# Attention on one core: another table of slots, two buffers for keys and queries, Newton steps on GpSimd

**Profile.** One profiled execution on the slowest core, in us unless ns is written; L12 is line 12 of the kernel. 1 busy time (PEld: TensorE's weight loads), 2 busy tenths in 40 slices (PEclk: granted clock), 3 DMA queues, 4 the chain that ended last, 5 costly groups with the idle time before them and its releaser, 6 DMA issues.

```text
span 1011.6 us, 13217 instructions
## 1 busy us (share of the span) xinstructions
PE 899.4 (89%) x5260; PEld 584.2 (58%) x5260; DVE 546.5 (54%) x1254; ACT 343.2 (34%) x578; POOL 112.6 (11%) x97
## 2 busy tenths in 40 slices
PE   3589898998989898775799899999999999999996
PEld 2345565655555555452577666666666666666664
DVE  2666656667667766651984253443535353535333
ACT  1337666667666766662352000000000000000000
POOL 1202010202020101001531000000101010101000
PEclk9778989999999998997899999999999999999999
DMA  5300100000000000000303310313121220303001
GB/s 162 112 27 1 27 1 27 1 27 1 28 1 2 1 2 1 1 1 10 122 1 85 93 32 4 68 34 68 34 63 40 42 60 12 89 1 68 1 21 62
DMA packets 20075, 36.22 MB, mean 36 GB/s; under 512 B 3577, under 2 KB 14457, under 8 KB 18985
## 3 DMA queue, kind: packets, MB, share of 16 engines
q1 hardware_dynamic: 19864, 34.28, 12.7%
q10 hardware_dynamic: 144, 1.05, 0.3%
HBM read 31.91 MB, written 3.41 MB: 35 GB/s over the span
## 4 chain that ended last, share of the span: by engine, by line
PE 41%; DVE 9%; issue 1%; DMA 1%; ACT 0%; SPq 0%; DVEq 0%
PE psum L1683 11%; PE psum L1725 10%; PE psum L1674 4%; PE psum L1706 3%; PE psum L1708 3%; PE psum L1714 3%; PE psum L1699 2%; DVE mu_w L1966 2%; PE psum L1656 2%; PE psum L1641 1%; PE psum L1666 1%; DVE xhi L1886 1%; DVE x L2003 1%; DVE hh L1992 1%; PE psum L1675 1%
## 5 line engine op out<-in xcount | busy, mean ns | idle before, releaser
L1093 ACT ACTIVATE s_PT<-psum 128x1024 f32<-128x1024 f32 x128 | 131.3, 1025 | 70.1 <-PE psum L937 69.7
L1861 ACT ACTIVATE sg<-psum 128x512 f32<-128x512 f32 x32 | 19.1, 597 | 396.0 <-PE psum L1708 396.0
L1725 PE MATMUL psum<-DW,hh 128*128 128x256 f32 x512 | 121.4, 380 | 5.1 <-DVE hh L1992 3.1
L1725 PEld LDWEIGHTS psum<-DW,hh 128*128 128x128 f32 x512 | 97.3, 191 | 31.8 <-issue 14.4
L2003 DVE SCALAR_TENSOR_TENSOR x<-psum,sums,x 128x256 f32<-128x256 f32 x128 | 56.0, 479 | 109.1 <-PE psum L1725 109.1
L1271 DVE TENSOR_REDUCE s_mx<-psum 128x2 f32<-128x514 f32 x128 | 87.9, 687 | 29.0 <-PE psum L951 28.0
L1272 DVE TENSOR_REDUCE s_mx<-psum 128x2 f32<-128x510 f32 x128 | 86.7, 678 | 0.0
L951 PE MATMUL psum<-s_KT,s_QX 49*128 49x512 f32 x256 | 67.0, 520 | 19.5 <-DVE s_mx L1272 18.5
L1978 DVE TENSOR_TENSOR aw<-psum,WB 128x512 f32<-128x512 f32 x32 | 22.1, 692 | 114.8 <-PE psum L1675 114.6
L1029 PE MATMUL psum<-s_PT,s_Vx 128*17 128x256 f32 x1280 | 80.1, 398 | 1.1 <-ACT s_PT L1093 1.1
L1008 PE MATMUL psum<-wkv,s_ctxT 128*128 128x512 f32 x160 | 77.0, 616 | 0.0
(11 more groups left out here) (191 smaller groups left out, 1437.7 us busy)
## 6 DMA issues: line engine op xcount, KB each, us to landing
WB<-w_dram SPq DMA_DIRECT2D x14, 512.0 KB
s_ctxT<-in_ctxT SPq DMA_DIRECT2D x8, 640.0 KB, 4.1
W<-in_w1T SPq DMA_DIRECT2D x8, 512.0 KB, 3.5
DW<-in_downT SPq DMA_DIRECT2D x8, 256.0 KB, 9.7
out<-x SPq DMA_DIRECT2D x4, 512.0 KB, 3.0
x<-in_x SPq DMA_DIRECT2D x1, 1536.0 KB, 10.9
wkv<-in_wkvT ACTq DMA_DIRECT2D x1, 1024.0 KB
MU<-in_muP SPq DMA_DIRECT2D x8, 128.0 KB, 4.2
```

Of the source, the lines that this page charges most:

```text
L1093: act.activation(PT[:, u % 8, :, :, :].rearrange("p a k n -> p (a k n)"), pair(1), ACT.Exp).then_inc(s_free, 1)
L1725: ins = pe.matmul(bank(OUT_Y)[:, (i % 2) * D:(i % 2 + 1) * D], hh[:, n % 2, k, i * P:(i + 1) * P], DW[n // NCH % 2][:, k, :], start=(k == ...
```

**Old kernel.**

| | before |
|---|---|
| time, median of three runs | 1017.98 us |
| the profiled execution: its time / its span | 1013.34 / 1011.6 us |
| TensorE (PE) busy, whole span | 899.4 us (89%) |
| VectorE (DVE) / ScalarE (ACT) / GpSimd (POOL) busy | 546.5 / 343.2 / 112.6 us |
| 480 to 1012 us, the experts: PE busy | 507.87 of 532 us |
| one small Newton operation on VectorE (L1235 to L1237) | 162 to 166 ns |
| GpSimd: scale and add of 128x256 (L890) / smallest fill | 570 / 99 ns |

**Task.**

```python
q = rms_norm(x @ Wq + bq, gq).reshape(b, -1, n, d)            # x is layernormed; n = 16 heads, d = 16
k = rms_norm(ctx_txt @ Wk + bk, gk).reshape(b, -1, n, d)
v = (ctx_txt @ Wv + bv).reshape(b, -1, n, d)
k_img = rms_norm(ctx_img @ Wk_img + bk_img, gk_img).reshape(b, -1, n, d)
v_img = (ctx_img @ Wv_img + bv_img).reshape(b, -1, n, d)
img_x = _attend(q, k_img, v_img)
txt_x = _attend(q, k, v, k_mask)
x = x + (txt_x + img_x).reshape(b, -1, n * d) @ Wo + bo
...
x = x + ffn(layernorm(x))
```

**Change tried.** The table of slots is another: at most two turnings or projections through the two banks fall into one slot, the division follows its turning by one or two slots ("div"), and the priming, the high parts of queries and those of keys have entries of their own. Priming is done tile by tile; the biased queries and keys (q, kf) have two buffers, so that the waits for their last reader are a batch older; VectorE makes only the first guess of the inverse root, and GpSimd does the three Newton steps as twelve operations and the scaling as a thirteenth, each linked to the one before. The high parts of the keys are two pieces of work, in slots of their own. Of the diff, only changed buffer declarations, semaphore names and buffer indices are left out.

```diff
@@ -762,9 +762,10 @@
 
 PERIOD = HEADS
 WHEN = dict(
-    xn=(-26,), q=(-22,), kv=(-20, -18, -16, -14), rms=(-13, -12), prime_q=(-10,), prime_k=(-9, -8),
-    kt=(-3, -2, 1, 2, 4, 6, 8, 9), qt1=(-3, 1, 4, 8), max=range(16), minus=(4, 8, 12, 16), qt2=(5, 9, 13, 17),
-    score=range(7, 23), pv=(11, 15, 19, 23), o=(12, 16, 20, 24), ot=(13, 17, 21, 25), att=(26,), wo=(28,), ln2=(30, 31))
+    xn=(-26,), q=(-24,), kv=(-22, -18, -16, -14), rms=(-12,), prime_q=(-10, -9), high_q=(-6,), prime_k=(-8, -7, -5, -5),
+    high_k=(-4, -2), kt=(-1, 0, 1, 4, 5, 6, 9, 11), qt1=(-3, 3, 4, 7), max=range(16), minus=(4, 8, 12, 16),
+    qt2=(5, 9, 13, 17), score=range(7, 23), pv=(11, 15, 19, 23), o=(12, 16, 20, 24), ot=(13, 17, 21, 25),
+    div=(15, 19, 23, 26), att=(27,), wo=(28,), ln2=(32, 33))
 FIRST, LAST = WHEN["xn"][0] - 1, PERIOD * (B - 1) + WHEN["wo"][0] + 1
 T_ORDER = ("qt2", "kt", "qt1", "xn", "q", "kv")
 T_BANKS, O_BANK, OT_BANK = (4, 5), 6, 7
@@ -801,7 +802,8 @@
         Vx = [sb(f"Vx_{j}", [P, S, HEADS, HD + 1]) for j in range(3)]
         PT = sb("PT", [P, 8, 2, 2, SQ])
         ctxT = [sb(f"ctxT_{j}", [P, S, 2, P]) for j in range(2)]
-        xn, xnT, q, kf = sb("xn", [P, QT, D]), sb("xnT", [P, 2, SQ]), sb("q", [P, QT, D]), sb("kf", [P, NT, D])
+        xn, xnT = sb("xn", [P, QT, D]), sb("xnT", [P, 2, SQ])
+        q, kf = [sb(f"q_{j}", [P, QT, D]) for j in range(2)], [sb(f"kf_{j}", [P, NT, D]) for j in range(2)]
         junk, Osb = sb("junk", [P, D]), sb("Osb", [P, 2 * SQ])
         att, attT = sb("att", [P, QT, D]), sb("attT", [P, 2, SQ])
...
@@ -897,31 +901,38 @@
                     xs = x1[:, b * QT:(b + 1) * QT, :]
                     pool.tensor_tensor(xs, xs, spread(bo2[:], 1, QT), ALU.add).then_inc(bo_done, 1)
 
+                def rms(b):
+                    pool.wait_ge(rms_seed, b + 1)
+                    for _ in range(3):
+                        cp.link(pool.tensor_tensor(tmp[:], ms[:], rs[:], ALU.mult))
+                        cp.link(pool.tensor_tensor(tmp[:], tmp[:], rs[:], ALU.mult))
+                        cp.link(pool.tensor_scalar(tmp[:], tmp[:], -0.5, 1.5, ALU.mult, ALU.add))
+                        cp.link(pool.tensor_tensor(rs[:], tmp[:], rs[:], ALU.mult))
+                    pool.tensor_scalar(rs[:, 0:QT], rs[:, 0:QT], float(HD) ** -0.5, None, ALU.mult).then_inc(rms_done, 1)
+
                 def low_queries(b):
                     Q = Qtok[b % 2]
                     pool.wait_ge(hiq_done, 2 * b + 1)
-                    pool.tensor_tensor(Q[:, :, :, 16:32], heads(q[:]), Q[:, :, :, 0:16], ALU.subtract).then_inc(qtok_done, 1)
+                    pool.tensor_tensor(Q[:, :, :, 16:32], heads(q[b % 2][:]), Q[:, :, :, 0:16], ALU.subtract).then_inc(qtok_done, 1)
 
                 def low_keys(b):
                     K = Ktok[b % 2]
                     pool.wait_ge(hik_done, 2 * b + 1)
-                    pool.tensor_tensor(K[:, :, :, 32:48], heads(kf[:]), K[:, :, :, 0:16], ALU.subtract).then_inc(ktok_done, 1)
+                    pool.tensor_tensor(K[:, :, :, 32:48], heads(kf[b % 2][:]), K[:, :, :, 0:16], ALU.subtract).then_inc(ktok_done, 1)
 
                 for t in Ktok + Qtok:
                     pool.memset(t[:, :, :, 48:64], 0.0).then_inc(zeroed, 1)
                 for slot in range(FIRST, LAST):
                     for b, _ in due(slot + 1, "xn"):
                         norm(b)
-                    for b, k in due(slot + 1, "kv"):
-                        if k == 0 and b:
+                    for b, _ in due(slot, "rms"):
+                        rms(b)
+                    for b, _ in due(slot, "high_q"):
+                        low_queries(b)
+                    for b, i in due(slot, "high_k"):
+                        if i == 0:
+                            low_keys(b)
                             add_bias(b)
-                    for b, _ in due(slot, "prime_q"):
-                        low_queries(b)
-                    for b, i in due(slot, "prime_k"):
-                        if i:
-                            low_keys(b)
-                            if b == 0:
-                                add_bias(b)
 
             @block.tensor
             def _(pe):
@@ -1106,17 +1117,17 @@
...
                 def high_queries(b):
                     act.wait_ge(q_ready, b + 1)
                     for lo in (0, 32):
-                        act.activation(Qtok[b % 2][:, :, :, lo:lo + 16].bitcast(F32R), heads(q[:]), ACT.Copy).then_inc(hiq_done, 1)
-
-                def high_keys(b):
+                        act.activation(Qtok[b % 2][:, :, :, lo:lo + 16].bitcast(F32R), heads(q[b % 2][:]), ACT.Copy).then_inc(hiq_done, 1)
+
+                def high_keys(b, i):
                     act.wait_ge(k_ready, b + 1)
-                    for lo in (0, 16):
-                        act.activation(Ktok[b % 2][:, :, :, lo:lo + 16].bitcast(F32R), heads(kf[:]), ACT.Copy).then_inc(hik_done, 1)
+                    act.activation(Ktok[b % 2][:, :, :, 16 * i:16 * i + 16].bitcast(F32R), heads(kf[b % 2][:]), ACT.Copy
+                                   ).then_inc(hik_done, 1)
 
                 def keys_and_values(b, k):
                     act.wait_ge(kb_done, NT * b + k + 1)
...
@@ -1154,13 +1165,12 @@
                         squares_of_queries(b)
                     for b, k in due(slot, "kv"):
                         keys_and_values(b, k)
-                    for b, _ in due(slot, "prime_q"):
+                    for b, _ in due(slot, "high_q"):
                         high_queries(b)
-                    for b, i in due(slot, "prime_k"):
-                        if i:
-                            high_keys(b)
                     for b, gr in due(slot, "o"):
                         copy_sums(b, gr)
+                    for b, i in due(slot, "high_k"):
+                        high_keys(b, i)
                     for b, _ in due(slot, "att"):
                         copy_out(b)
 
@@ -1214,54 +1224,44 @@
 
                 def bias_queries(b):
                     o = see(dve, "q", b)
-                    if b:
-                        dve.wait_ge(qtok_done, b)
-                        dve.wait_ge(hiq_done, 2 * b)
-                    else:
+                    if b >= 2:
+                        dve.wait_ge(qtok_done, b - 1)
+                        dve.wait_ge(hiq_done, 2 * b - 2)
+                    elif b == 0:
                         dve.wait_ge(g["q_in"], 48)
-                    dve.tensor_tensor(q[:], o.rearrange("p (t n) -> p t n", t=QT), spread(g["bq"][:], 1, QT), ALU.add
+                    dve.tensor_tensor(q[b % 2][:], o.rearrange("p (t n) -> p t n", t=QT), spread(g["bq"][:], 1, QT), ALU.add
                                       ).then_inc(freed("q", b), 1)
 
                 def bias_keys(b, k):
                     o = see(dve, "kv", b, k)
-                    if b and k == 0:
-                        dve.wait_ge(ktok_done, b)
-                        dve.wait_ge(hik_done, 2 * b)
-                    elif k == 0:
+                    if b >= 2 and k == 0:
+                        dve.wait_ge(ktok_done, b - 1)
+                        dve.wait_ge(hik_done, 2 * b - 2)
+                    elif b == k == 0:
                         dve.wait_ge(g["kv_in"], 80)
-                    dve.tensor_tensor(kf[:, k, :], o[:, 0:D], g["bkv"][:, kind[k], 0:D], ALU.add).then_inc(kb_done, 1)
-
-                def newton():
-                    c.link(dve.scalar_tensor_tensor(tmp[:], ms[:], -0.5, rs[:], ALU.mult, ALU.mult))
-                    c.link(dve.tensor_tensor(tmp[:], tmp[:], rs[:], ALU.mult))
-                    c.link(dve.scalar_tensor_tensor(rs[:], tmp[:], 1.5, rs[:], ALU.add, ALU.mult))
-
-                def rms_first(b):
+                    dve.tensor_tensor(kf[b % 2][:, k, :], o[:, 0:D], g["bkv"][:, kind[k], 0:D], ALU.add).then_inc(kb_done, 1)
+
+                def rms_start(b):
                     dve.wait_ge(acc, 6 * b + 6)
                     vi, yi = ms[:].bitcast(I32), rs[:].bitcast(I32)
                     c.link(dve.tensor_scalar(ms[:], ms[:], 1.0 / D, EPS_RMS, ALU.mult, ALU.add))
                     c.link(dve.tensor_scalar(yi, vi, 1, None, ALU.logical_shift_right))
-                    c.link(dve.tensor_scalar(yi, yi, -1.0, float(MAGIC), ALU.mult, ALU.add))
-                    newton()
-
-                def rms_last(b):
-                    newton()
-                    newton()
-                    dve.tensor_scalar(rs[:, 0:QT], rs[:, 0:QT], float(HD) ** -0.5, None, ALU.mult).then_inc(rms_done, 1)
-
-                def prime_queries(b):
+                    dve.tensor_scalar(yi, yi, -1.0, float(MAGIC), ALU.mult, ALU.add).then_inc(rms_seed, 1)
+
+                def prime_queries(b, i):
                     dve.wait_ge(rms_done, b + 1)
                     if b == 0:
                         dve.wait_ge(g["g_in"], 80)
-                    for i in range(QT):
```

(48 more changed lines are left out.)

**Estimate beforehand.** TensorE, nearly full in the eight staggered attention batches (41.24 us busy of 45), was taken as the bound; 15 + 5 + 2 - 3, about 19 us of 1018, gave likeliest 1000 us, range 986 to 1014.

**Effect.** Slower: a run takes 1.2% more time than it did.

The changed kernel takes 1030.64 us (median of four, 1026.86 to 1033.44) against 1017.04 us before (also four runs, the three above and one more): 1.012 times as long, with a 95% interval of 1.0086 to 1.0155. In what follows the quotient of two medians can differ from the ratio given with an interval by up to 0.002 (here it is 1.013).

A forecast was written before the change was run, and what follows sets the result against it.

The forecast's parts named there:

- At most two turnings in a slot take away about 2 us a batch: Attention batches: most of TensorE's 2.3 us a batch waiting for ScalarE's copy before turnings of queries goes, about 15 us.
- VectorE's Newton steps and the later division halve the wait before the maxima, 5 us: Attention batches: Newton steps on GpSimd and later division halve TensorE's 1.2 us a batch wait for VectorE's reductions, 5 us.
- Waits before the turning of the sums: Attention batches: TensorE's waits before the sums are turned get shorter, 2 us allowed.
- 3 us lost to new collisions and to a longer chain ahead of batch 0: Attention and its start: new collisions and a longer Newton chain ahead of batch 0 cost 3 us.
- GpSimd's thirteen dependent operations might be too slow for the priming behind them: Query priming: operations outlast two slots, VectorE and maxima stall, 3 to 4 us a batch lost, about 1026 us; slower 0.11.

**Why the prediction was wrong.**

The forecast was about 1000 us, nearly 2% faster; the kernel took 1030.6 us against 1017.0 us before.

**The outcome's main cause is the order of work in GpSimd's and ScalarE's queues, and not the table's core idea.** The change put the three Newton steps on GpSimd ahead of the normalisation of the batch after, and one copy of key parts on ScalarE behind another batch's values. Moving the normalisation ahead of the steps, with nothing else touched, took the time from 1030.6 to 1001.2 us; moving the copy alone one slot earlier took it to 1008.2 us; both took it to 986.2 us, which is 3.2% faster than the kernel before. All of the loss, and more, hung on two places in the order.

**"At most two turnings in a slot take away about 2 us a batch": right.** TensorE's wait before a slot's third turning, for ScalarE's copy of an earlier one, was 16.0 us in 14 places before and is no longer in the list after. The prediction had 15 us.

**"VectorE's Newton steps and the later division halve the wait before the maxima, 5 us": the size was wrong for the kernel as it stood, and the mechanism held.** Over all batches that wait went from 18.5 to 16.3 us only. In the stretch that the prediction had read, 150 to 340 us, it fell by more than half, from 4.4 to 0.7 us, and VectorE's wait ahead of the division, 24.9 us there before, is gone; most of the 18.5 us stood in the first and the last batches, which that stretch does not show, and there it did not fall. The move is a gain by itself: where no normalisation waited behind them, steps on GpSimd against steps on VectorE, all in one slot, were 1001.2 against 1010.1 us. Waits before the turning of the sums fell by 4.7 us, where 2 us had been allowed.

**"3 us lost to new collisions and to a longer chain ahead of batch 0": this is the term that failed.** Inside the batches the new waits are 21.9 us (11.8 us on the normalised rows, 10.1 us before the first turning of keys), against 22.9 us that the change took away: the gains of 22 us in the sum came, and the loss ate them. Ahead of batch 0 it is 10.7 us: VectorE's first maximum is at 65.4 us in place of 54.7. In the changed kernel's start GpSimd finishes the steps at 41.6 us, the next batch's rows follow, TensorE turns them at 43.13 us and projects the queries up to 48.7 us; VectorE has the bias of those queries ahead of the priming of batch 0's keys, so that begins at 49.36 us in place of 40.93. With the normalisation ahead of the steps, the rows are turned at 29.86 us, batch 0's keys are primed from 43.00 us and the first maximum is at 57.4 us; with both edits it is at 54.7 us, as before the change.

**"GpSimd's thirteen dependent operations might be too slow for the priming behind them": the right operations, the wrong victim.** The estimate of 0.2 to 0.3 us each was right: they stand 0.28 us apart and take 3.6 us. The priming of queries waits 0.2 us for them. What they hurt was an instruction that does not depend on them and only stands behind them: the normalisation, 3.6 us late and behind a wait of 23.65 us for the first guess. The prediction asked what depends on the moved work, and not what stands behind it in the engine that it moved to. The same question, put to ScalarE, would have found the second wait: the copy of the keys, whose input had been there for 8.8 us (at 313.7 us, for a copy at 322.5 us), stood behind another batch's values.

The Trainium skill's page "PSUM — Partial Sum Buffer", section "Engine vs sequencer instructions", says that the queues of ScalarE, VectorE and GpSimd are strict first in, first out. The traces agree: in the changed kernel the normalisation at 295.84 us, whose inputs were there at 77.4 us and whose buffer was free at 244.7 us, ran only behind the 23.65 us wait and the steps; with the normalisation ahead one ran at 197.60 us, 22 us before the Newton steps of the same stretch.

**What the waits cost is more than their length.** Removing 21.9 us of waits took 35.7 us from the batches. Behind one wait of 1.65 us before the turning of keys, TensorE's granted clock fell to the lower of its two levels (1.2 in place of 2.4 GHz; the stretch has 0.53), and the forty value matmuls took 3.58 us in place of 2.35. It fell so behind six of the twelve new waits of 1.65 to 2.01 us, and not behind the other six. Over all batches the granted clock was 0.95 in the changed kernel and 0.99 with both edits. The prediction has no term for the clock, though it cost time before as well: added up over stretches of 2 us, the batches lack 18.8 us of full speed before, 18.1 us in the changed kernel and 3.4 us with both edits. In the kernel before, the clock was low from 66.7 to 83 us of the trace, soon after the first maximum, and it fell behind four of the six waits of 1.55 us before the turning of the sums, and behind none of the seven waits of 1.62 or 1.63 us before a third turning. What sets the one kind apart from the other is not shown.

What is left of the 20 us between the two profiled executions, 3.3 us in the tail and 3.6 us in the experts, is not tied to the change by any run. It goes with a lower clock in the profiled run (0.67 against 0.80 in the tail). With both edits the tail takes 28.0 us, against 28.2 before. The experts took 536.8 to 537.1 us at a granted clock of 0.99 in three of the six traces (before, the copy moved alone, the steps on VectorE) and 539.9 to 540.7 us at 0.98 in the other three; why is open, and a comparison of two profiled executions can carry up to 3.9 us of it.

**What to carry to other kernels.**

When work moves to an idle engine, list what stands behind it in that engine's program order, and move what needs nothing of it ahead of its waits: an engine that is 13% busy held up one that is nearly full. When a table of slots takes waits away and the time does not fall, compare the list of waits before the limiting engine line by line: a new name in it, not the sum, shows where the gain went. Removing a short wait can be worth more than its length where the clock falls behind it, so read the granted clock behind a wait before pricing it.

**What the runs showed of the hardware.**

- Small dependent operations on GpSimd (128x6) are busy 0.20 us and stand 0.28 us apart; on VectorE it was about 0.17 us, 0.20 apart. Thirteen, scaling included, took 3.6 us on GpSimd; VectorE's nine without the scaling took 1.8 us (37.92 to 39.72 us in the start of before).
- The pair of normalisations on GpSimd takes 1.09 to 1.13 us from the second batch on where it runs ahead of the Newton steps, and 1.26 to 1.51 us in the changed kernel, where VectorE primes queries at the same time.
- Waits of 1.55 to 2.01 us in a TensorE stream that is otherwise nearly full were enough to go with the lower of the two granted clocks right behind them; with the two new waits gone the batches ran at 0.99. Not every one did: the 1.66 us wait that ended at 323.67 us was followed by value matmuls of 2.35 us, and the length does not tell which do.
